# Graph layers of a four-layer network: transposes and value product in two stages, rows normalised on GpSimd, another order of steps where layers meet

## The chip, the cores and the metric

The kernel runs on one core of a Trainium2 chip. The metric is the device time of one execution in microseconds, as the median of several runs. All times below are microseconds.

## The reference

Sixteen batches of 512 nodes with 128 features, and one 0/1 adjacency of 512 x 512 for each batch, go through four graph layers. Each layer normalises its input over the features, takes the positive part, and adds its result to the input.

```python
h = relu(layernorm(x)); x = x + L0(h, adj)   # masked attention, 4 heads, then a layernorm with gamma, beta
h = relu(layernorm(x)); x = x + L1(h, adj)   # graph attention, softmax over columns
h = relu(layernorm(x)); x = x + L2(h, adj)   # scores by kind of edge, sigmoid
h = relu(layernorm(x)); x = x + L3(h, adj)   # graph attention, softmax over rows

def L1(h, adj):                              # L3 is the same but for the axis of the softmax
    Wh = h @ W
    e = leaky_relu((Wh @ a1)[:, :, None] + (Wh @ a2)[:, None, :], 0.2)
    att = softmax(where(adj > 0, e, -9e15), axis=2)
    return elu(att @ Wh)
```

## The kernel before

X, the 16 batches of rows, stays in SBUF from start to end; each layer adds to it in place. A batch is four tiles of 128 nodes. Each layer is a pipeline over the batches: in step t of a layer, the stage with lag k works on batch t − k. Each engine has its own program, and all of them walk the list ORDER (L1323) of pairs (layer, step), so the order of the list is the order of the work on each engine and, in a step, the order of the statements in that engine's `step`. Layer 0 is `layer0` (names att_), layers 1 and 3 are `graph_attention` with last_layer False and True (names gat_, the semaphores of the two apart), layer 2 is `layer2` (names kinds_). Engines are told apart as the profile does: PE is TensorE, DVE VectorE, ACT ScalarE, POOL GpSimd, SP SyncE.

A batch goes through a graph layer so. In stage 0 VectorE takes the moments of its rows, GpSimd makes scale and shift of them (norm.on_pool, L109), and VectorE applies them at the end of its step (normalise, L790, apply_on_dve, L130), which gives xn. In stage 1 TensorE transposes xn into psE (L946), ScalarE takes the positive part to SBUF (hT, rectify, L898), and TensorE makes from hT the row of terms psR (L974) and the projected rows psW (L979), which ScalarE copies to wh (L906). VectorE makes the mask `away` (L809). In stage 2 VectorE adds psR and away to four tiles of scores with their maximum (L746), ScalarE adds the own term under the leaky function (rises, L855), then peak, ntop (the negative maximum, VectorE, L762), and four exponentials with their sums (L876). In stage 3 VectorE inverts the sums (L775) and GpSimd scales (L710): in layer 1 the probabilities, 512 wide, in layer 3 the projected rows, 128 wide. In layer 1 the probabilities must then be transposed: TensorE writes psT in two buffers of one tile of probabilities each (L958), ScalarE copies tiles 0 and 2 to probT (L883), VectorE tiles 1 and 3 (L768). Then TensorE makes the value product psO (weighed, L1001), which a row of the trace counts as x32. The stage after, VectorE negates (neg), ScalarE exponentiates (expneg), VectorE makes elu (L787), and GpSimd adds it to X (L715). The next value product waits for elu, which reads psO.

In layer 1 the transposes, their copies and the value product are all in the step of lag 4, and elu has lag 5. In layer 3 the product has lag 3 and elu lag 4. Buffers: three of wh in layer 3 and four in layer 1, one probT. ScalarE's step in both graph layers is: (layer 1: copy of tile 0), leaky tile 0, hT, leaky tiles 1 to 3, peak, (layer 1: copy of tile 2), expneg, the exponentials with the copy of wh between them.

In ORDER the first layer ends while the second begins, and so on: (1, 0) and (1, 1) come between (0, 17) and (0, 18), the first three steps of the kinds layer among the last five of layer 1, and the first two of layer 3 before and behind (2, 17). GpSimd and SyncE walk the same list; the masks of the next batch are fetched by DMAs from GpSimd's queue (L724), and the rows of the output leave by SyncE's.

## Time and profile before

| | |
|---|---|
| median of 3 runs | 1122.77 (1118.08 to 1124.04) |
| profiled execution | 1122.35, of which the span of instructions 1120.5 |
| busy share of the span | PE 79%, PEld 61%, DVE 74%, ACT 68%, POOL 52% |
| mean granted clock of TensorE | 0.968 |
| mean DMA rate | 55 GB/s |

The shares are means over stages with different limits: layer 0 takes the first 451 or so, layer 1 runs alone from about 500 to 610, the kinds layer from about 665 to 966, layer 3 from about 998 to 1097. So the table says which engine is busy, and not what a change in one stage is worth; that is read from the timelines of that stage. In a timeline a row is an instruction or several like ones in a row: its start, the time it took, engine, line, operation, output and inputs, how many, and in brackets how long the engine had been idle before and what ended that.

### The profile page before, as it was taken

How to read it: one execution, taken by the hardware profiler on the slowest of the kernel's cores; microseconds unless marked ns; L12 is line 12 of the kernel's file. 1: busy time of each engine (PE TensorE's matmuls, PEld its weight loads, DVE VectorE, ACT ScalarE, POOL GpSimd, SP SyncE). 2: the span in 40 equal slices, each digit the busy share in tenths (PEclk: the TensorE clock that was granted, in tenths of full speed). 3: DMA queues.
4: the chain of work that ended last, by engine and by line, in shares of the span. 5: the costliest groups of instructions: out<-in, count | busy, mean ns of one | idle time of the engine just before them, and what ended most of it. 6: DMA issues, size and time to landing. Idle time of an engine off the chain costs nothing. (4 is left out here: it accounts for less than half of the span.)

```text
span 1120.5 us, 20990 instructions
## 1 busy us (share of the span) xinstructions
PE 890.8 (79%) x6118; PEld 677.9 (61%) x6148; DVE 823.6 (74%) x2476; ACT 767.1 (68%) x1685; POOL 582.1 (52%) x884
## 2 busy tenths in 40 slices
PE   2678888888887888567787678998989898777775
PEld 1455555555555556356666666777777777556664
DVE  2467767777666677578888349888888988779993
ACT  1577777878777788377877737666675655288885
POOL 3114444444444423575665567676767675144553
PEclk9999999999999999789999879999999999889999
DMA  6444443444443422233332211121212120001011
GB/s 151 96 90 96 93 94 85 86 85 88 96 94 79 104 69 51 38 58 49 47 57 39 38 19 20 21 38 20 38 19 39 20 39 1 1 11 38 29 32 45
DMA packets 61505, 62.02 MB, mean 55 GB/s; under 512 B 7632, under 2 KB 48592, under 8 KB 61264
## 3 DMA queue, kind: packets, MB, share of 16 engines
q0 software_dynamic: 25344, 25.17, 15.8%
q1 hardware_dynamic: 36048, 35.52, 12.2%
q8 instruction: 50, 0.82, 0.3%
q14 instruction: 63, 0.52, 0.2%
HBM read 56.46 MB, written 4.19 MB: 54 GB/s over the span
## 5 line engine op out<-in xcount | busy, mean ns | idle before, releaser
L416 ACT ACTIVATE att_prob<-att_score,att_low 128x512 f32<-128x512 f32 x256 | 183.9, 720 | 90.9 <-DVE att_low L296 90.9
L508 PE MATMUL att_psT<-all_kept,att_prob 128*128 128x128 f32 x1024 | 164.3, 284 | 39.0 <-ACT att_prob L416 39.0
L508 PEld LDWEIGHTS att_psT<-all_kept,att_prob 128*128 128x128 f32 x1024 | 116.5, 142 | 107.6 <-ACT att_prob L416 82.4
L296 DVE CUSTOM_DVE_ANT_0 att_score<-att_psS,att_away 128x512 f32<-128x512 f32 x256 | 169.1, 678 | 1.9 <-issue 1.9
L1116 DVE COPY_PREDICATED kinds_chosen<-kinds_is_kind,kinds_psS 128x256 f32<-128x256 uint16 x384 | 135.2, 441 | 41.9 <-PE kinds_psS L1254 39.8
L493 PE MATMUL att_psS<-att_ks,att_qs 96*128 96x512 f32 x256 | 114.4, 478 | 34.8 <-DVE att_low L296 12.5
L1252 PE MATMUL kinds_psS<-kinds_hhi,kinds_ahi 128*128 128x512 f32 x256 | 115.4, 451 | 2.8 <-DVE kinds_chosen L1116 1.0
L425 ACT ACTIVATE att_probT<-att_psT 128x512 f32<-128x512 f32 x192 | 112.6, 587 | 3.3 <-PE att_psT L508 1.3
L1254 PE MATMUL kinds_psS<-kinds_hhi,kinds_alo 128*128 128x512 f32 x256 | 100.5, 393 | 0.0
L855 ACT ACTIVATE gat_leaky<-gat_score,gat_wh 128x512 f32<-128x512 f32 x128 | 84.7, 714 | 23.0 <-DVE gat_top L746 11.6
L1253 PE MATMUL kinds_psS<-kinds_hlo,kinds_ahi 128*128 128x512 f32 x256 | 99.9, 390 | 0.0
L113 POOL TENSOR_SCALAR att_post_var<-att_post_mv 128x4 f32<-128x4 f32 x16 | 3.1, 193 | 180.7 <-DVE att_post_mv L102 180.5
L876 ACT ACTIVATE gat_prob<-gat_leaky,gat_ntop 128x512 f32<-128x512 f32 x128 | 90.8, 714 | 1.3 <-DVE gat_ntop L762 1.3
L1088 POOL TENSOR_TENSOR kinds_alo<-kinds_haT,kinds_ahi 128x512 fp32r<-128x512 f32 x64 | 88.9, 1388 | 5.3
L1001 PE MATMUL gat_psO<-gat_wh,gat_probT 128*128 128x128 f32 x512 | 66.8, 293 | 27.3 <-DVE gat_elu L787 26.4
L1163 ACT ACTIVATE kinds_chosen<-kinds_psS 128x512 f32<-128x512 f32 x64 | 38.3, 599 | 68.3 <-remote 47.3
L1001 PEld LDWEIGHTS gat_psO<-gat_wh,gat_probT 128*128 128x128 f32 x512 | 63.8, 206 | 30.6 <-DVE gat_elu L787 29.5
L746 DVE CUSTOM_DVE_ANT_0 gat_score<-gat_psR,gat_away 128x512 f32<-128x512 f32 x128 | 81.5, 677 | 0.0
L715 POOL TENSOR_TENSOR all_x<-all_x,gat_elu 128x512 f32<-128x512 f32 x32 | 41.4, 1294 | 72.5 <-DVE gat_elu L787 72.5
L493 PEld LDWEIGHTS att_psS<-att_ks,att_qs 96*128 96x128 f32 x256 | 48.5, 194 | 50.5 <-issue 24.7
L1001 PE MATMUL gat_psO<-gat_whs,gat_prob 128*128 128x128 f32 x512 | 61.3, 278 | 21.5 <-DVE gat_elu L787 21.5
L1001 PEld LDWEIGHTS gat_psO<-gat_whs,gat_prob 128*128 128x128 f32 x512 | 58.4, 192 | 24.4 <-DVE gat_elu L787 24.4
(135 smaller groups left out, 2182.8 us busy)
## 6 DMA issues: line engine op xcount, KB each, us to landing
all_adj<-in_adj POOLq DMA_DIRECT2D x48, 512.0 KB, 5.7
att_qs<-att_qhi SPq DMA_DIRECT2D x128, 64.0 KB, 3.6
att_ks<-att_khi SPq DMA_DIRECT2D x128, 64.0 KB, 2.0
all_x<-in_x SPq DMA_DIRECT2D x16, 256.0 KB, 3.0
att_qs<-att_qlo SPq DMA_DIRECT2D x64, 64.0 KB, 2.3
att_ks<-att_klo SPq DMA_DIRECT2D x64, 64.0 KB, 2.0
out<-all_x SPq DMA_DIRECT2D x16, 256.0 KB, 2.3
att_rows<-in_rows SPq DMA_DIRECT2D x1, 1024.0 KB, 5.5
```

The lines of the kernel that those rows point to most:

```text
L296: nc.vector.tensor_tensor_reduce(score[:, hd, :], psS[:, hd, :], away[:, b.par, nt * NODES:(nt + 1) * NODES], 1.0, FAR, ALU.add, ALU.min, ...
L416: nc.scalar.activation(prob[:, g % 2, hd, :], score[:, hd, :], ACT.Exp, bias=low[:, g % 2, hd:hd + 1], scale=-1.0, accum_out=total[:, b.pa ...
L425: nc.scalar.activation(probT[:, nt // 2, :, hd, (nt % 2) * P:(nt % 2 + 1) * P], psT[:, hd % 2, :, :], ACT.Copy).then_inc(s["probT_act"], 1)
L493: nc.tensor.matmul(psS[:, hd, :], qs[:, b.par, hd, nt * P:(nt + 1) * P], ks[:, b.par, hd, :], start=True, stop=True).then_inc(s["score_psu ...
L508: last = nc.tensor.transpose(psT[:, hd % 2, mt, :], prob[:, g % 2, hd, mt * P:(mt + 1) * P], c["ident"])
L876: nc.scalar.activation(prob[:, n % DEEP, t, :], leaky[:, t, :], ACT.Exp, bias=ntop[:, n % 2, t:t + 1], accum_out=total[:, n % 2, t:t + 1]) ...
L1001: last = nc.tensor.matmul(psO[:, t * DIM:(t + 1) * DIM], weights, values, start=(mt == 0), stop=(mt == TILES - 1))
L1088: nc.gpsimd.tensor_tensor(alo[:, b1.par, kd, :], haT[:], ahi[:, b1.par, kd, :].bitcast(F32), ALU.subtract).then_inc(s["alo_ready"], 1)
L1116: nc.vector.copy_predicated(chosen[:, t % 2, halves[i]], is_kind[:, kind - 2, cols[i]], psS[kind - 1][:, halves[i]]).then_inc(s["score_tak ...
L1252: nc.tensor.matmul(psS[kd][:], ahi[:, b.par, kd, cols], hi, start=True, stop=False)
L1253: nc.tensor.matmul(psS[kd][:], ahi[:, b.par, kd, cols], lo, start=False, stop=False)
L1254: last = nc.tensor.matmul(psS[kd][:], alo[:, b.par, kd, cols], hi, start=False, stop=kd > 0)
```

## The change

Four things are changed. In the attention layer GpSimd's spread of the reciprocals stands ahead of the post-norm instead of behind its application. In layer 1 the transposes and their copies stay at lag 4 (now TURN) and the value product goes to lag 5, with two buffers of probT and five of wh, so that the layer has one step more; VectorE's two copies move within its step, and so do ScalarE's. In both graph layers GpSimd applies the norm, not VectorE, and ScalarE takes hT first. In ORDER the steps where layers meet stand otherwise. Places in SBUF move with it, and two waits of the kinds layer on the layer ahead (take_first, gates).

```diff
@@ -248,6 +248,12 @@
     def on_pool(pool):
         def step(found):
             b0, _, _, b3, b4 = found
+            if b3:
+                pool.wait_ge(s["rtotal_ready"], b3.n + 1)
+                if b3.n >= 1:
+                    pool.wait_ge(s["share_psum"], b3.n)
+                nc.gpsimd.tensor_scalar(spread[:], rtotal[:].unsqueeze(3).broadcast_to([P, TILES, HEADS, HDIM]),
+                                        1.0, 1.0, ALU.mult, ALU.mult).then_inc(s["spread_ready"], 1)
             if b4:
...
@@ -256,12 +262,6 @@
...
-            if b3:
-                pool.wait_ge(s["rtotal_ready"], b3.n + 1)
-                if b3.n >= 1:
-                    pool.wait_ge(s["share_psum"], b3.n)
-                nc.gpsimd.tensor_scalar(spread[:], rtotal[:].unsqueeze(3).broadcast_to([P, TILES, HEADS, HDIM]),
-                                        1.0, 1.0, ALU.mult, ALU.mult).then_inc(s["spread_ready"], 1)
...
@@ -630,17 +630,19 @@
...
-    WEIGH = 3 if last_layer else 4
+    TURN = 4
+    WEIGH = 3 if last_layer else 5
     ELU = WEIGH + 1
     LAGS = ELU + 1
-    DEEP = WEIGH - 1
+    DEEP = 2 if last_layer else 3
+    KEEP = WEIGH
...
@@ -648,13 +650,13 @@
...
     else:
-        probT = k.sb("probT", [P, TILES, NODES])
+        probT = k.sb("probT", [P, 2, TILES, NODES])
...
@@ -726,6 +728,11 @@
...
             if b0:
                 norm.on_pool(nc, pool, b0, s["xn_ready"], b0.n - 1)
+                if b0.n >= 2:
+                    pool.wait_ge(s["hT_psum"], b0.n - 1)
+                elif last_layer:
+                    pool.wait_ge(ahead["adjT_psum"], 4 * BATCH)
+                norm.apply_on_pool(nc, pool, xn[:, b0.par, :], x_tiles(X, b0), b0).then_inc(s["xn_ready"], 1)
             if b3:
                 scale(b3.n)
...
@@ -763,9 +770,9 @@
...
         def evacuate(n, t):
             dve.wait_ge(s["probT_psum"], 4 * n + t + 1)
-            if n >= 1:
-                dve.wait_ge(s["pv_done"], n)
-            nc.vector.tensor_copy(probT[:, :, t * P:(t + 1) * P], psT[:, t % 2, :, :]
+            if n >= 2:
+                dve.wait_ge(s["pv_done"], n - 1)
+            nc.vector.tensor_copy(probT[:, n % 2, :, t * P:(t + 1) * P], psT[:, t % 2, :, :]
                                   ).then_inc(s["probT_dve"], 1)
...
@@ -786,13 +793,6 @@
...
-        def normalise(b):
-            if b.n >= 2:
-                dve.wait_ge(s["hT_psum"], b.n - 1)
-            elif last_layer:
-                dve.wait_ge(ahead["adjT_psum"], 4 * BATCH)
-            norm.apply_on_dve(nc, dve, xn[:, b.par, :], x_tiles(X, b), b).then_inc(s["xn_ready"], 1)
...
@@ -810,8 +810,8 @@
...
         def step(found):
-            b0, b1, b2, b3 = found[0], found[1], found[2], found[3]
-            weigh, last = found[WEIGH], found[ELU]
+            b0, b1, b2, b3, last = found[0], found[1], found[2], found[3], found[ELU]
+            turn = None if last_layer else found[TURN]
...
@@ -821,26 +821,25 @@
...
             if b2:
                 masked_scores(b2.n, 1)
+            if turn:
+                evacuate(turn.n, 1)
+            if b2:
                 masked_scores(b2.n, 2)
                 masked_scores(b2.n, 3)
             if b3:
                 reciprocals(b3.n)
             if b2:
                 summits(b2.n)
-            if weigh and not last_layer:
-                evacuate(weigh.n, 1)
             if last:
                 negatives(last.n)
+            if turn:
+                evacuate(turn.n, 3)
             if b2:
                 negated(b2.n)
             if b1:
                 mask(b1)
-            if weigh and not last_layer:
-                evacuate(weigh.n, 3)
             if last:
                 elus(last.n)
-            if b0:
-                normalise(b0)
...
@@ -901,26 +900,27 @@
...
-            if n >= DEEP + 1:
-                act.wait_ge(s["prob_ready" if last_layer else "pv_done"], (4 if last_layer else 1) * (n - DEEP))
-            nc.scalar.activation(wh[:, n % (DEEP + 1), :, :], psW[:, :, 0:DIM + 1], ACT.Copy
+            if n >= KEEP:
+                act.wait_ge(s["prob_ready" if last_layer else "pv_done"], (4 if last_layer else 1) * (n - KEEP + 1))
+            nc.scalar.activation(wh[:, n % KEEP, :, :], psW[:, :, 0:DIM + 1], ACT.Copy
...
         def step(found):
-            b1, b2, weigh, last = found[1], found[2], found[WEIGH], found[ELU]
-            if weigh and not last_layer:
-                evacuate(weigh.n, 0)
+            b1, b2, last = found[1], found[2], found[ELU]
+            turn = None if last_layer else found[TURN]
+            if b1:
+                rectify(b1.n)
+            if turn:
+                evacuate(turn.n, 0)
             if b2:
                 rises(b2.n, 0)
-            if b1:
-                rectify(b1.n)
-            if b2:
                 rises(b2.n, 1)
+            if turn:
+                evacuate(turn.n, 2)
+            if b2:
                 rises(b2.n, 2)
                 rises(b2.n, 3)
                 peaks(b2.n)
-            if weigh and not last_layer:
-                evacuate(weigh.n, 2)
             if last:
                 exp_of_negatives(last.n)
...
@@ -996,18 +996,19 @@
...
         def step(found):
             b1, weigh = found[1], found[WEIGH]
+            turn = None if last_layer else found[TURN]
             if b1:
                 rows_to_columns(b1)
-            if weigh and not last_layer:
-                transpose_probs(weigh.n)
+            if turn:
+                transpose_probs(turn.n)
             if b1:
                 project(b1.n)
             if weigh:
@@ -1157,14 +1159,16 @@
...
             u = 4 * b.n + t
+            if u == 0:
+                act.wait_ge(ahead["pv_done"], BATCH)
...
         def gates(b, t):
-            if b.n == 0 and t == 0:
-                act.wait_ge(ahead["pv_done"], BATCH)
+            if b.n == 1 and t == 0:
+                act.wait_ge(ahead["x_updated"], BATCH)
             act.wait_ge(s["leaky_ready"], 4 * b.n + t + 1)
...
@@ -1320,8 +1324,8 @@
...
-ORDER = ([(0, t) for t in range(18)] + [(1, 0), (1, 1), (0, 18), (1, 2), (0, 19)]
-         + [(1, t) for t in range(3, 17)] + [(2, 0), (1, 17), (2, 1), (1, 18), (1, 19), (2, 2), (1, 20)]
+ORDER = ([(0, t) for t in range(17)] + [(1, 0), (0, 17), (1, 1), (0, 18), (1, 2), (0, 19)]
+         + [(1, t) for t in range(3, 16)] + [(1, 16), (2, 0), (1, 17), (1, 18), (2, 1), (1, 19), (1, 20), (2, 2), (1, 21)]
          + [(2, t) for t in range(3, 17)] + [(3, 0), (2, 17), (3, 1), (2, 18)] + [(3, t) for t in range(2, 20)])
...
```

ScalarE, one step of the last layer in mid course: in before (gat_hT is the transposed rows, gat_leaky the leaky pass over one tile of scores):

```order
L855 ACTIVATE gat_leaky<-gat_score,gat_wh 128x512
L898 ACTIVATE gat_hT<-gat_psE 128x512
L855 ACTIVATE gat_leaky<-gat_score,gat_wh 128x512 x3
L862 ACTIVATE gat_peak<-gat_summit 128x4
L890 ACTIVATE gat_expneg<-gat_neg 128x512
```

And the same step on ScalarE now:

```order
L897 ACTIVATE gat_hT<-gat_psE 128x512
L854 ACTIVATE gat_leaky<-gat_score,gat_wh 128x512 x4
L861 ACTIVATE gat_peak<-gat_summit 128x4
L889 ACTIVATE gat_expneg<-gat_neg 128x512
L875 ACTIVATE gat_prob,gat_total<-gat_leaky,gat_ntop 128x512 x2
```

hT has moved ahead of the first leaky pass, and all four passes stand behind it.

VectorE, the second half of one step of layer 1 in mid course, before (ISA is the score pass and the read of its maximum; gat_summit, gat_ntop, gat_away and gat_elu as above):

```order
L746 ISA gat_score,gat_top<-gat_psR,gat_away 128x512
L746 ISA gat_top 128x1
L775 RECIPROCAL gat_rtotal<-gat_total 128x4
L755 TENSOR_TENSOR gat_summit<-gat_top,gat_wh 128x4
L768 COPY gat_probT<-gat_psT 128x4x128
L781 TENSOR_SCALAR gat_neg<-gat_psO 128x512
L762 TENSOR_SCALAR gat_ntop<-gat_peak 128x4
L809 TENSOR_SCALAR gat_away<-all_adj 128x2048
L768 COPY gat_probT<-gat_psT 128x4x128
L787 SCALAR_TENSOR_TENSOR gat_elu<-gat_expneg,gat_psO 128x512
L130 TENSOR_SCALAR gat_xn<-all_x,gat_norm_rstd,gat_norm_shift 128x128 x4
```

And the same on VectorE now:

```order
L775 COPY gat_probT<-gat_psT 128x4x128
L753 ISA gat_score,gat_top<-gat_psR,gat_away 128x512
L753 ISA gat_top 128x1
L753 ISA gat_score,gat_top<-gat_psR,gat_away 128x512
L753 ISA gat_top 128x1
L782 RECIPROCAL gat_rtotal<-gat_total 128x4
L762 TENSOR_TENSOR gat_summit<-gat_top,gat_wh 128x4
L788 TENSOR_SCALAR gat_neg<-gat_psO 128x512
L775 COPY gat_probT<-gat_psT 128x4x128
L769 TENSOR_SCALAR gat_ntop<-gat_peak 128x4
L809 TENSOR_SCALAR gat_away<-all_adj 128x2048
L794 SCALAR_TENSOR_TENSOR gat_elu<-gat_expneg,gat_psO 128x512
```

The first copy stands two scores ahead of the reciprocals, the second ahead of ntop, and xn is gone from behind elu.

TensorE, where layer 1 meets the kinds layer, before (gat_psO is the value product, gat_psT the transposes, kinds_psH and kinds_psA the transposes of the kinds layer's first steps):

```order
L1001 MATMUL gat_psO<-gat_wh,gat_probT 128x128 x16
L1299 MATMUL kinds_psH<-all_kept,kinds_h_new 128x128 x4
L1270 MATMUL kinds_psA<-all_ident_bf,all_adj 128x128 x16
L958 MATMUL gat_psT<-all_kept,gat_prob 128x128 x16
L1001 MATMUL gat_psO<-gat_wh,gat_probT 128x128 x16
L958 MATMUL gat_psT<-all_kept,gat_prob 128x128 x16
L1001 MATMUL gat_psO<-gat_wh,gat_probT 128x128 x16
L1299 MATMUL kinds_psH<-all_kept,kinds_h_new 128x128 x4
```

And TensorE at the same place now:

```order
L958 MATMUL gat_psT<-all_kept,gat_prob 128x128 x16
L1001 MATMUL gat_psO<-gat_wh,gat_probT 128x128 x16
L1303 MATMUL kinds_psH<-all_kept,kinds_h_new 128x128 x4
L1274 MATMUL kinds_psA<-all_ident_bf,all_adj 128x128 x16
L958 MATMUL gat_psT<-all_kept,gat_prob 128x128 x16
L1001 MATMUL gat_psO<-gat_wh,gat_probT 128x128 x32
L1303 MATMUL kinds_psH<-all_kept,kinds_h_new 128x128 x4
```

The transposes of batch 14 stand ahead of the kinds step, and the last two value products in a row with no transposes between them.

## Rows read from the trace of the kernel before

**Rows 1.** Chain that ended last (page, part 4), by engine and line.
```profile
DVE gat_xn L130 2%; DVE gat_score L746 2%; PE gat_psO L1001 1%; DVE gat_norm_parts L94 1%; ACT gat_leaky L855 1%; DVE gat_away L809 1%; DVE gat_elu L787 0%; DVE gat_norm_mv L102 0%; ACT gat_peak L862 0%; PE gat_psR L974 0%; PE gat_psW L979 0%; DVE gat_top L746 0%; POOLq L1340 0%; POOL all_x L715 0%; ACT gat_expneg L890 0%
```

**Rows 2.** Timeline, TensorE, last layer: start, us, engine, line, operation, count, [idle before].
```profile
1031.96 3.84 PE L1001 MATMUL gat_psO<-gat_whs,gat_prob 128*128 128x128 f32 x32 [1.30 <-DVE gat_elu L787]
1035.63 0.60 PE L946 MATMUL gat_psE<-all_kept,gat_xn 128*128 128x128 f32 x4
```

**Rows 3.** Timeline, ScalarE, same step of the last layer.
```profile
1035.35 0.72 ACT L855 ACTIVATE gat_leaky<-gat_score,gat_wh 128x512 f32<-128x512 f32 x1 [1.02 <-issue]
1036.27 0.60 ACT L898 ACTIVATE gat_hT<-gat_psE 128x512 f32<-128x512 f32 x1 [0.20 <-PE gat_psE L946]
1036.76 1.94 ACT L855 ACTIVATE gat_leaky<-gat_score,gat_wh 128x512 f32<-128x512 f32 x3
1038.60 0.19 ACT L862 ACTIVATE gat_peak<-gat_summit 128x4 f32<-128x4 f32 x1
```

**Rows 4.** Timeline, VectorE, same step of the last layer.
```profile
1031.22 0.68 DVE L787 SCALAR_TENSOR_TENSOR gat_elu<-gat_expneg,gat_psO 128x512 f32<-128x512 f32 x1
1031.82 2.07 DVE L130 TENSOR_SCALAR gat_xn<-all_x,gat_norm_rstd,gat_norm_shift 128x128 f32<-128x128 f32 x4
...
1038.82 0.17 DVE L762 TENSOR_SCALAR gat_ntop<-gat_peak 128x4 f32<-128x4 f32 x1 [0.65 <-ACT gat_peak L862]
...
1039.50 0.68 DVE L787 SCALAR_TENSOR_TENSOR gat_elu<-gat_expneg,gat_psO 128x512 f32<-128x512 f32 x1
```

**Rows 5.** Timeline, TensorE, one step of the first graph layer.
```profile
547.79 3.84 PE L1001 MATMUL gat_psO<-gat_wh,gat_probT 128*128 128x128 f32 x32 [1.68 <-DVE gat_elu L787]
551.47 0.60 PE L946 MATMUL gat_psE<-all_kept,gat_xn 128*128 128x128 f32 x4
551.90 1.04 PE L958 MATMUL gat_psT<-all_kept,gat_prob 128*128 128x128 f32 x8
```

**Rows 6.** Timeline, ScalarE, same step of the first graph layer.
```profile
552.54 0.60 ACT L883 ACTIVATE gat_probT<-gat_psT 128x512 f32<-128x512 f32 x1 [2.50 <-PE gat_psT L958]
553.03 0.71 ACT L855 ACTIVATE gat_leaky<-gat_score,gat_wh 128x512 f32<-128x512 f32 x1
553.65 0.59 ACT L898 ACTIVATE gat_hT<-gat_psE 128x512 f32<-128x512 f32 x1
```

**Rows 7.** Timeline, VectorE, same step of the first graph layer.
```profile
556.88 0.68 DVE L768 COPY gat_probT<-gat_psT 128x512 f32<-128x512 f32 x1
```

**Rows 8.** Timeline, GpSimd, same step of the first graph layer.
```profile
553.39 2.70 POOL L710 TENSOR_SCALAR gat_prob<-gat_prob,gat_rtotal 128x512 f32<-128x512 f32 x4
```

**Rows 9.** Timeline, TensorE: value products with a long idle before them.
```profile
506.11 3.84 PE L1001 MATMUL gat_psO<-gat_wh,gat_probT 128*128 128x128 f32 x32 [1.91 <-DVE gat_elu L787]
...
620.74 5.46 PE L1001 MATMUL gat_psO<-gat_wh,gat_probT 128*128 128x128 f32 x32 [1.91 <-DVE gat_elu L787]
...
1104.43 3.84 PE L1001 MATMUL gat_psO<-gat_whs,gat_prob 128*128 128x128 f32 x32 [2.37 <-DVE gat_elu L787]
```

**Rows 10.** Timeline, VectorE, as the first graph layer starts.
```profile
493.71 0.67 DVE L762 TENSOR_SCALAR gat_ntop<-gat_peak 128x4 f32<-128x4 f32 x1 [1.43 <-ACT gat_peak L862]
```

**Rows 11.** Timeline, GpSimd, at the same time.
```profile
491.67 2.69 POOL L710 TENSOR_SCALAR gat_prob<-gat_prob,gat_rtotal 128x512 f32<-128x512 f32 x4
```

**Rows 12.** Timeline, TensorE, where two layers meet.
```profile
455.76 1.11 PE L946 MATMUL gat_psE<-all_kept,gat_xn 128*128 128x128 f32 x4 [4.76 <-DVE gat_xn L130]
...
648.84 1.09 PE L958 MATMUL gat_psT<-all_kept,gat_prob 128*128 128x128 f32 x4 [2.21 <-DVE gat_probT L768]
...
657.11 1.04 PE L958 MATMUL gat_psT<-all_kept,gat_prob 128*128 128x128 f32 x8
...
661.04 3.84 PE L1001 MATMUL gat_psO<-gat_wh,gat_probT 128*128 128x128 f32 x32 [1.39 <-DVE gat_elu L787]
```

**Rows 13.** Timeline, VectorE, where the kinds layer meets the last.
```profile
952.82 1.98 DVE L130 TENSOR_SCALAR gat_xn<-all_x,gat_norm_rstd,gat_norm_shift 128x128 f32<-128x128 f32 x4 [2.08 <-POOL gat_norm_shift L123]
```

**Rows 14.** Busy time by stretch: length, PE, PEld, DVE, ACT, POOL, granted clock, DMA, GB/s.
```profile
620.00:625.00 5.00, 4.26 (x24) 4.27 (x25) 4.46 (x20) 3.96 (x12) 3.82 (x7) 0.67 0.02 3
```

More of the change, by code:

```diff
@@ L625, in graph_attention @@
 def graph_attention(nc, ctx, c, X, adj, adj_got, adj_in, w, codes, out, ahead, last_layer):
-    WEIGH = 3 if last_layer else 4
+    TURN = 4
+    WEIGH = 3 if last_layer else 5
     ELU = WEIGH + 1
     LAGS = ELU + 1
-    DEEP = WEIGH - 1
+    DEEP = 2 if last_layer else 3
+    KEEP = WEIGH
     k = Build(nc, ctx, "gat3" if last_layer else "gat1", c["arena"])
-    k.at(64 if last_layer else 144)
+    k.at(64 if last_layer else 143.25)
     xn = k.sb("xn", [P, 2, ROW])
@@ L642, in graph_attention @@
         k.at(72)
-    wh = k.sb("wh", [P, DEEP + 1, TILES, DIM + 1])
+    wh = k.sb("wh", [P, KEEP, TILES, DIM + 1])
     k.at(80 if last_layer else 0)
@@ L650, in graph_attention @@
         whs = k.sb("whs", [P, 2, TILES, DIM])
-        k.at(160)
     else:
-        probT = k.sb("probT", [P, TILES, NODES])
+        probT = k.sb("probT", [P, 2, TILES, NODES])
+    k.at(159.75)
     neg = k.sb("neg", [P, ROW])
@@ L656, in graph_attention @@
     elu = k.sb("elu", [P, ROW])
-    k.at(143.5 if last_layer else 142.75)
+    k.at(142.75)
     norm = Norm(k, "norm", c)
@@ L682, in own @@
     def own(n, t):
-        return wh[:, n % (DEEP + 1), t, DIM:DIM + 1]
+        return wh[:, n % KEEP, t, DIM:DIM + 1]
     def on_sp(sp):
@@ L706, in scale @@
                 if last_layer:
-                    out_, in_ = whs[:, n % 2, t, :], wh[:, n % (DEEP + 1), t, 0:DIM]
+                    out_, in_ = whs[:, n % 2, t, :], wh[:, n % KEEP, t, 0:DIM]
                 else:
@@ L754, in summits @@
                 dve.wait_ge(s["peak_ready"], n)
-            nc.vector.tensor_tensor(summit[:], top[:], wh[:, n % (DEEP + 1), :, DIM], ALU.add
+            nc.vector.tensor_tensor(summit[:], top[:], wh[:, n % KEEP, :, DIM], ALU.add
                                     ).then_inc(s["summit_ready"], 1)
@@ L880, in evacuate @@
             act.wait_ge(s["probT_psum"], 4 * n + t + 1)
-            if n >= 1:
-                act.wait_ge(s["pv_done"], n)
-            nc.scalar.activation(probT[:, :, t * P:(t + 1) * P], psT[:, t % 2, :, :], ACT.Copy
+            if n >= 2:
+                act.wait_ge(s["pv_done"], n - 1)
+            nc.scalar.activation(probT[:, n % 2, :, t * P:(t + 1) * P], psT[:, t % 2, :, :], ACT.Copy
                                  ).then_inc(s["probT_act"], 1)
@@ L998, in weighed @@
                     cols = slice(t * P, (t + 1) * P)
-                    weights = prob[:, n % DEEP, mt, cols] if last_layer else probT[:, mt, cols]
-                    values = whs[:, n % 2, mt, :] if last_layer else wh[:, n % (DEEP + 1), mt, 0:DIM]
+                    weights = prob[:, n % DEEP, mt, cols] if last_layer else probT[:, n % 2, mt, cols]
+                    values = whs[:, n % 2, mt, :] if last_layer else wh[:, n % KEEP, mt, 0:DIM]
                     last = nc.tensor.matmul(psO[:, t * DIM:(t + 1) * DIM], weights, values,
@@ L1036, in layer2 @@
     haT = k.sb("haT", [P, NODES])
-    k.at(144)
-    alpha = k.sb("alpha", [P, 2, TILES, NODES])
+    k.at(143.25)
     chosen = k.sb("chosen", [P, 2, NODES])
     leaky = k.sb("leaky", [P, 2, NODES])
-    k.at(143.25)
+    k.at(151.5)
+    alpha = k.sb("alpha", [P, 2, TILES, NODES])
+    k.at(142)
     norm = Norm(k, "norm", c)
```

2 lines of the change are left out of this document (1 added, 1 removed).

## The prediction

> **What bounds the kernel now.** I read the chain of waits first, then the timelines of the engines for one step of each graph layer, then the stretches in which two layers meet. The chain charges the row normalisation on VectorE (gat_xn) with more than any other group [rows 1]. That invites the conclusion that taking it off VectorE shortens every step. The timelines say otherwise.
>
> In the last graph layer the loop that repeats is this: elu on VectorE, value product on TensorE, transpose of the rows (psE) behind it, hT and three leaky passes and the peak on ScalarE, ntop, away and the next elu on VectorE. From rows: elu 1031.22 to product 1031.96, .74; to psE 1035.63, 3.67; to hT 1036.27, .64; to the three leaky passes 1036.76, .49; to the peak 1038.60, 1.84, and ntop 1038.82, .22; and over ntop and away to elu 1039.50, .68. Sum 8.28, which is exactly the distance of the two elus [rows 2 to 4]. gat_xn (1031.82, 2.07) is not in the loop: VectorE has it done long before it idles .65 for the peak [rows 4]. And the first leaky pass (1035.35) is not either: ScalarE does it in the gap before psE is ready, and hT then still has .20 to wait [rows 3].
>
> In the first graph layer one step takes (620.74 − 506.11) / 11 = 10.42 [rows 9]. Its loop has the same members and three more: the eight transposes of probabilities that begin before psE has left [rows 5], the copy of psT on ScalarE with one leaky pass ahead of hT [rows 6], and a copy of psT on VectorE between away and elu, .6 of the loop (556.88, .68 with what overlaps) [rows 7]. gat_xn comes after that elu and is not in the loop either.
>
> **The change part by part.**
>
> *ScalarE's order, last layer.* hT now stands ahead of all four leaky passes. The leaky pass that used ScalarE's gap comes behind hT, on the loop: .61 more ((1038.60 − 1036.76) / 3, as the passes overlap [rows 3]). Step 8.28 + .61 = 8.89, twelve steps from the first elu to the last: **+7.3**. Bounds: 0, if hT were late enough for nothing to fit ahead of it (it isn't, its idle is .20), and +8.6 with the pass at its own .72, twelve times.
>
> *Two stages and the new order, first layer.* The loop without any disturbance: .74 + 3.67 + .64 (to hT) + .49 hT + .49 copy + .61 + .61 leaky + .49 copy + .61 + .61 leaky + .22 peak to ntop + .68 = 9.87; .55 less than 10.42. But look at GpSimd. Its scaling of the probabilities takes 2.70 in four passes of .675 [rows 8], as soon as VectorE has the reciprocals. VectorE's copy of psT now stands between the second and third score, and waits for the eight transposes, which end .43 + 1.04 after psE starts [rows 5], that is 5.9 after elu; copy and two scores at .6 each bring the reciprocals to about 7.8, and scaling runs from 8.05 to 10.75. In the kernel before, ntop came after it. Now ntop falls due at 9.18 and away at 9.26, in the middle. The trace has one such meeting: ntop at 493.71 took .67, not .17, and ended as the scaling that began at 491.67 and took 2.69 ended [rows 4, 10, 11]. I let ntop wait for the end of the pass that runs (9.40) and away for that of the next (10.08), plus .54 to .60: elu at 10.5 to 10.6, a step of 10.55. Over the ten steps from first to eleventh elu **+1.3**. Bounds: −5.5 (ten times −.55, no meeting) and +7.8 (both lose a whole pass beyond this, 11.2).
>
> The Trainium skill ("SBUF — State Buffer", Who interferes with whom) says that VectorE and GpSimd share one pair of ports under an exclusive lock, and that copies and tensor_scalar operations between SBUF tiles can take it while the loser stands still for a whole instruction. By that rule all of the saved .55 a step goes, as in the +1.3; with no lock the term is −5.5. The trace agrees so far, by the .67 of ntop.
>
> *Rows normalised on GpSimd.* VectorE loses 2.07 a step, GpSimd gains four passes that I price by the whole scaling, 2.70 at most (its tiles are four times as large). VectorE's gain is off both loops: 0. GpSimd has the room, its passes need only be ready for the next step's psE. If GpSimd were late, psE would be: up to 2.70 a step, which I give no weight, because psE wants them only in the next step.
>
> *Spread ahead of the post-norm, attention layer.* It waits for the reciprocals either way, and the four post-norm passes come behind it; nothing on SyncE's queue is passed. 0, bounds −2 and +2.
>
> *Attention and first graph layer meet.* TensorE stands 4.76 for the first xn [rows 12]. With step 0 of the graph layer ahead of attention's step 17 that wait goes. But the layer has one more step in the pipeline before its first elu, and GpSimd then has post-norm chains, row norms and xn back to back. I come to **−1.6** at the first elu, between −4.8 (all of the wait) and +5.8 (one step of 10.55 less the wait).
>
> *First graph layer and kinds layer meet.* Before, TensorE's program has the kinds step (psH, psA) ahead of the transposes of batches 14 and 15; after, those of 14 stand ahead of it and the last two products follow each other. So the waits inside the transposes of 14 go (1.43 and 2.21, the latter at 648.84), and of the 3.93 from the transposes of 15 to the product (657.11 to 661.04) about 2.0 stays for the chain from the product before over neg, expneg and elu [rows 12]: −1.9. Together **−5.5**; bounds +2 (nothing goes and one product is at the slower clock, below) and −9 (3.5 more, if the codes too come earlier).
>
> *Kinds and last layer meet.* VectorE waits 2.08 for the norm and does xn in 1.98 ahead of the last choose [rows 13]; both go to GpSimd. TensorE holds the second choose back, so not all 4.06 is gained: **−2.6** (0 to −4.1).
>
> *The clock.* This is the term that decides. The longer steps leave TensorE idle longer between the projection and the value product: in the last layer 1.30 [rows 2] + .61 = 1.91, in the first about 2.15 (1.68 before [rows 5], more because the projection is earlier and elu later). The trace before has five idles of 1.9 to 3.0 ahead of this product: 1.91 at 506.11, product 3.84; 1.91 at 620.74, product 5.46, at granted clock .67 in 620 to 625; 2.37 at 1104.43, product 3.84 [rows 9, 14]; and two more of these two kinds that are not shown, 3.00 with 5.47 and 2.17 with 3.84. Two of five were followed by a stretch at the lower of the two levels (1.2, not 2.4 GHz), each for 5.46 − 3.84 = 1.62 on the loop. All steps with idle 1.67 to 1.69 kept 3.84. After the change 11 + 12 = 23 steps have an idle of 1.9 or more: 23 × .4 × 1.62 = **+14.9**. Bounds 0 and 23 × 1.62 = +37.
>
> *Sum.* 7.3 + 1.3 − 1.6 − 5.5 − 2.6 + 14.9 = +13.8 on the profiled execution, whose time is 1122.35 (span 1120.5 and 1.85 around it), .4 under the median of the three runs. 1136.
>
> **The rivals.**
>
> A, the clock holds. The idles of 2.17 and 2.37 near the end, at full clock, speak for it; 620.74 speaks against it. Then +13.8 − 14.9 = −1.1: 1121, no change that can be told.
>
> B, GpSimd and VectorE don't meet and the clock holds. The scaling would have to begin .9 later or two passes earlier; nothing in the order says so, but GpSimd's own new work, if it is late, shifts the scaling behind away. Then the first layer's term is −5.5 in place of +1.3: 1122.35 − 7.9 = 1114, faster. It decides from the point where ntop starts more than .1 before or after a pass.
>
> C, the meeting is worse: ntop and away each lose a whole pass, step 11.2, idle 2.8 and the clock as forecast: +7.8 in place of +1.3, 1142.6.
>
> D, xn was on the loop after all, as the chain of waits has it: then 23 × 2.07 = 47.6 would be gained, 1075. The sums of 8.28 leave no room for it.
>
> **How the numbers follow.** The forecast with falls of the clock .52, A .22, B .15, C .09, D .02. The measurement can't tell less than .5% (5.6) from no change. Faster (under 1117.2): B and D and a fifth of A, .21. Same (1117.2 to 1128.4): the rest of A and the cases of the forecast with fewer than five falls, .22. Slower: .57. The likeliest case by itself reaches from 1126 (3 falls) to 1146 (16 falls); with the others the range that leaves out two in ten is 1113 to 1146.
>
> **What would show it.** Right: elu to elu 8.9 in the last layer, with four leaky passes in a row behind hT; 10.5 to 10.6 in the first, with ntop above .3 or away starting late under the scaling; some of the value products at 5.4, with a granted clock under 1 in these stages; the kinds layer's first product about 6 earlier than before, less what the falls cost. Wrong: products of 3.84 throughout (A), a step of 9.9 in the first layer (B), or a last layer at 8.3, which would mean that hT isn't what the loop waits for.

## The result and the profile after

The changed kernel takes 1131.51 (median of 8 runs, 1127.5 to 1134.69), the one before 1122.86 (8 runs): ratio 1.0084, 95% interval [1.006, 1.0107]. That is slower by 8.7, or .8%, where 13 was forecast. The profiled execution takes 1131.59, span 1129.8, mean granted clock .954 (.968 before).

Where the time went is read by cutting both spans at the same five instructions of TensorE: attention's last score product, the value products of batch 1 and batch 11 of the first graph layer, the kinds layer's first product, the value product of batch 1 of the last layer. The marks of after, from TensorE's timeline:

```profile
442.44 0.48 PE L493 MATMUL att_psS<-att_ks,att_qs 96*128 96x512 f32 x1
...
502.87 3.84 PE L1001 MATMUL gat_psO<-gat_wh,gat_probT 128*128 128x128 f32 x32 [1.50 <-DVE gat_elu L794]
...
602.02 3.84 PE L1001 MATMUL gat_psO<-gat_wh,gat_probT 128*128 128x128 f32 x32 [1.50 <-DVE gat_elu L794]
...
652.24 0.48 PE L1256 MATMUL kinds_psS<-kinds_hhi,kinds_ahi 128*128 128x512 f32 x1
...
983.14 3.84 PE L1001 MATMUL gat_psO<-gat_whs,gat_prob 128*128 128x128 f32 x32 [1.92 <-DVE gat_elu L794]
```

| stretch | before | after | difference |
|---|---|---|---|
| start to attention's last score product | 445.94 | 442.44 | −3.5 |
| from there to product 1 of the first graph layer | 60.17 | 60.43 | +.3 |
| ten steps of that layer | 104.20 | 99.15 | −5.05 |
| to the kinds layer's first product | 54.76 | 50.22 | −4.5 |
| to product 1 of the last layer | 333.76 | 330.90 | −2.9 |
| to the end | 121.67 | 146.66 | +25.0 |
| span | 1120.5 | 1129.8 | +9.3 |

The first row is no effect: over the profiles of this study in which attention is the same code, its last score product stands anywhere from 439.8 to 449.1. So the stretches are compared, not the spans. The two rows that name the kinds layer vary from profile to profile too, by 1.2 to 2.3 where the code is the same; the part on why the prediction was right comes back to them.

The last layer loses 25.0. One step of it on TensorE, ScalarE and VectorE, which answers to [rows 2 to 4]:

```profile
1032.49 5.47 PE L1001 MATMUL gat_psO<-gat_whs,gat_prob 128*128 128x128 f32 x32 [1.91 <-DVE gat_elu L794]
```

```profile
1038.43 0.60 ACT L897 ACTIVATE gat_hT<-gat_psE 128x512 f32<-128x512 f32 x1 [3.57 <-PE gat_psE L946]
1038.92 2.54 ACT L854 ACTIVATE gat_leaky<-gat_score,gat_wh 128x512 f32<-128x512 f32 x4
```

```profile
1031.76 0.68 DVE L794 SCALAR_TENSOR_TENSOR gat_elu<-gat_expneg,gat_psO 128x512 f32<-128x512 f32 x1
...
1041.60 0.17 DVE L769 TENSOR_SCALAR gat_ntop<-gat_peak 128x4 f32<-128x4 f32 x1 [2.91 <-ACT gat_peak L861]
...
1042.28 0.68 DVE L794 SCALAR_TENSOR_TENSOR gat_elu<-gat_expneg,gat_psO 128x512 f32<-128x512 f32 x1
```

ScalarE stands 3.57 with nothing to do (1.94 in a step whose product takes 3.84) and then makes four leaky passes in a row. Steps with a product of 3.84 take 8.89 (982.40 to 991.29), those with 5.47 take 10.52 (the elus above). Thirteen products stand behind an idle of 1.91 or 1.92, and ten of them take 5.46 or 5.47. (The expectations below count nine of twelve: they put the thirteenth, at 1104.51, to the drain, the last steps, in which no new batch comes in.) Of the last two, behind 2.17, one takes 5.41:

```profile
1104.51 5.46 PE L1001 MATMUL gat_psO<-gat_whs,gat_prob 128*128 128x128 f32 x32 [1.91 <-DVE gat_elu L794]
...
1112.14 5.41 PE L1001 MATMUL gat_psO<-gat_whs,gat_prob 128*128 128x128 f32 x32 [2.17 <-DVE gat_elu L794]
```

The eleven slow products take 17.8 more than 3.84 each. Without that the last stretch would be 128.8, and 7.2 of the 25.0 are left for the longer step. The busy time by stretch (length, PE, PEld, DVE, ACT, POOL, granted clock, DMA share, GB/s) puts the two graph layers side by side:

```profile
540.00:550.00 10.00, 8.11 (x64) 7.10 (x63) 7.01 (x26) 8.02 (x19) 8.68 (x15) 1.00 0.38 56
1030.00:1040.00 10.00, 7.40 (x44) 6.54 (x43) 5.73 (x22) 6.43 (x16) 6.00 (x13) 0.83 0.09 28
```

The first layer gains. Its step is 9.90, TensorE's idle 1.50, and no product of the ten steps is slow. Here are the rows of VectorE and of GpSimd where the forecast saw them meet, against [rows 7, 8, 10, 11]:

```profile
557.70 0.69 DVE L775 COPY gat_probT<-gat_psT 128x512 f32<-128x512 f32 x1 [2.99 <-PE gat_psT L958]
...
560.96 0.22 DVE L769 TENSOR_SCALAR gat_ntop<-gat_peak 128x4 f32<-128x4 f32 x1
561.08 0.68 DVE L809 TENSOR_SCALAR gat_away<-all_adj 128x2048 bf16<-128x2048 bf16 x1
```

```profile
559.80 3.19 POOL L712 TENSOR_SCALAR gat_prob<-gat_prob,gat_rtotal 128x512 f32<-128x512 f32 x4 [0.80 <-DVE gat_rtotal L782]
```

ntop and away fall inside the scaling, as forecast (9.18 after elu at 551.78: 560.96). But VectorE pays only .05 (.22, not .17). GpSimd pays: its scaling takes 3.19, not 2.70, and in these ten steps no instruction waits for it.

### The profile page after: what moved, and what is told of

The parts are those of the page before. It is cut to its first block and busy times, and to the rows that moved or that the text cites. A ratio compares the mean times of both kernels' runs of the same rounds, so it can differ in the third digit from the quotient of the medians.

```text
span 1129.8 us, 20986 instructions
## 1 busy us (share of the span) xinstructions
PE 902.3 (80%) x6118; PEld 691.9 (61%) x6148; DVE 777.8 (69%) x2348; ACT 767.3 (68%) x1685; POOL 644.7 (57%) x1012
## 5 line engine op out<-in xcount | busy, mean ns | idle before, releaser
L255 POOL TENSOR_SCALAR att_spread<-att_rtotal 128x512 f32<-128x512 f32 x16 | 10.0, 624 | 198.6 <-DVE att_rtotal L318 198.6
L1001 PE MATMUL gat_psO<-gat_whs,gat_prob 128*128 128x128 f32 x512 | 80.2, 331 | 29.2 <-DVE gat_elu L794 29.2
L1001 PEld LDWEIGHTS gat_psO<-gat_whs,gat_prob 128*128 128x128 f32 x512 | 77.4, 243 | 32.1 <-DVE gat_elu L794 32.1
```

The lines of the kernel that those rows point to most:

```text
L1001: last = nc.tensor.matmul(psO[:, t * DIM:(t + 1) * DIM], weights, values, start=(mt == 0), stop=(mt == TILES - 1))
```

## The experiments

My theory after the result: ScalarE's order alone makes the last layer's step .61 longer; the longer idle ahead of the value product then brings most of them to the lower clock; xn is on no loop.

**One leaky pass first.** The changed kernel, last layer only:

```diff
+            early = 1 if last_layer else 0
+            if b2:
+                for t in range(early):
+                    rises(b2.n, t)
             if b1:
                 rectify(b1.n)
...
             if b2:
-                rises(b2.n, 0)
-                rises(b2.n, 1)
+                for t in range(early, 2):
+                    rises(b2.n, t)
...
```

> The changed kernel, with one leaky pass ahead of hT in the last layer again, as before the change; all else stays changed. My theory: ScalarE's order alone lengthens the last layer's step (8.89 against 8.28) and with it the idle ahead of the value product (1.91 against 1.30), after which the clock falls. Then the step is 8.28, the products take 3.84 but for the drain, and the time is 1131.5 - 7.3 (twelve steps) - 14.7 (nine slow products of 1.63) = 1109.5, down to 1107 if the two slow products of the drain go too. Rival one: the clock falls for another reason (GpSimd's new work, or the kinds layer ending earlier); then only the 7.3 come back, 1124. Rival two: the leaky pass costs nothing and the layer is long because of something else: 1131.

Measured 1109.48, as my theory had it, ratio to before .9887 [.9824, .9951].

```profile
1027.68 3.84 PE L1005 MATMUL gat_psO<-gat_whs,gat_prob 128*128 128x128 f32 x32 [1.30 <-DVE gat_elu L794]
```

Step 8.28, idle 1.30, all products of the loop 3.84; only one in the drain is slow (5.33). From product 1 to the end it takes 123.1, not 146.7. One statement of ScalarE's order costs the change 22, and the changed kernel without it is faster than before, by 1.1%.

**Idle filled.** The order stays changed, TensorE gets something to do:

```diff
+            if b1 and weigh and last_layer and weigh.n >= 1:
+                for t in range(TILES):
+                    nc.tensor.matmul(psI[:, t * DIM:(t + 1) * DIM], c["ident"], c["ident"], start=True, stop=True)
             if weigh:
                 weighed(weigh.n)
```

> The changed kernel; in each step of the last layer TensorE also does four products of 128x128 into a free bank between the projection and the value product (their result is used by nothing). ScalarE's order stays changed. My theory: the step stays 8.89, but the idle is some 0.9 shorter and the clock holds, so only the slow products go: 1131.5 - 14.7 = 1116.8, or 1113.6 without those of the drain. Rival: the products are slow for another reason than the idle ahead of them: 1131.5, or more by the four products.

Measured 1119.25, ratio .9951 [.9924, .9978], between my 1116.8 and the rival's 1131.5 and nearer to mine; last stretch 132.2.

```profile
1024.36 3.84 PE L1003 MATMUL gat_psO<-gat_whs,gat_prob 128*128 128x128 f32 x32 [1.02 <-DVE gat_elu L796]
...
1031.18 1.06 PE L1018 MATMUL gat_psI<-all_kept 128*128 128x128 f32 x8
```

The step is still 8.89 (1024.36 to 1033.25), and all thirteen products ahead of the drain take 3.84; the two in the drain, which nothing fills, take 5.47 and 5.43. TensorE's granted clock is 1.00 from 988 to 1100, where it was .87 over the same steps of the changed kernel (982 to 1112). Less what slow products take above 3.84, the last stretch is 121.7 with one leaky pass first, 129.0 here and 128.8 in the changed kernel. So of the 23.5 between the changed kernel and the one with one pass first, 7.2 are the order itself (12 x .61 = 7.3) and 16.3 the clock. In this layer the slow products come with the idle ahead of them and go when it is filled, with GpSimd's new work left in place.

**hT first, in the kernel before.**

```diff
-            if b2:
+            if b2 and not last_layer:
                 rises(b2.n, 0)
             if b1:
                 rectify(b1.n)
+            if b2 and last_layer:
+                rises(b2.n, 0)
```

> The kernel before, with hT ahead of all four leaky passes in the last layer, and nothing else of the change. My theory: 12 x .61 = 7.3 from the loop, and half to three quarters of the products at 5.46: 1122.9 + 7.3 + 10 x 1.62 = 1146, between 1140 and 1150. Rival, that the long last layer needs xn on GpSimd as well: 1123 to 1130.

Measured 1150.05, ratio 1.0227 [1.0174, 1.0281], at the far end of the range; last stretch 148.3, twelve slow products.

```profile
1026.03 5.47 PE L1003 MATMUL gat_psO<-gat_whs,gat_prob 128*128 128x128 f32 x32 [1.92 <-DVE gat_elu L787]
```

With xn on VectorE this stretch loses 26.7, in the changed kernel 25.0, so xn on GpSimd has no part in it.

**Three leaky passes first**, in the changed kernel (the loop of the first experiment over tiles 0 to 2).

> The changed kernel, with three leaky passes ahead of hT and one behind it in the last layer. With xn off VectorE the four scores are ready 4.1 after elu, ScalarE is free from 3.1 on and psE is ready at 5.1. My theory: two more passes leave the loop than before the change, step 8.28 - 2 x .61 = 7.06, where TensorE's own sequence (product, psE, wait for hT, projection: 7.0) comes level; the idle is near nothing and the clock holds. Time 1131.5 - 12 x (8.89 - 7.1) - 14.7 to -17.9 = 1092 to 1095. Rival: the scores or their waits hold ScalarE ahead of hT, and the step is 8.3 or more: 1107 or above.

Measured 1096.89, ratio .9755 [.9709, .9802], a little above my 1092 to 1095 and far from the rival.

```profile
1025.93 1.94 ACT L854 ACTIVATE gat_leaky<-gat_score,gat_wh 128x512 f32<-128x512 f32 x3
1028.37 0.60 ACT L897 ACTIVATE gat_hT<-gat_psE 128x512 f32<-128x512 f32 x1 [0.50 <-PE gat_psE L950]
```

```profile
1024.08 3.81 PE L1005 MATMUL gat_psO<-gat_whs,gat_prob 128*128 128x128 f32 x32 [0.51 <-POOL gat_whs L712]
...
1031.19 3.81 PE L1005 MATMUL gat_psO<-gat_whs,gat_prob 128*128 128x128 f32 x32 [0.16 <-DVE gat_elu L794]
```

Three passes fit ahead of hT with .50 to spare. This may be where xn on GpSimd pays in the last layer: with it on VectorE the scores would come some 2.0 later, by the length of xn, and the gap held one pass [rows 3, 4]. That is argued, not shown: three passes first with xn on VectorE was not run. The step alternates between 7.11 and 7.46, since every other time the product waits for GpSimd's scaling.

**xn on VectorE again**, in the changed kernel:

```diff
-                norm.apply_on_pool(nc, pool, xn[:, b0.par, :], x_tiles(X, b0), b0).then_inc(s["xn_ready"], 1)
...
             if last:
                 elus(last.n)
+            if b0:
+                normalise(b0)
```

> The changed kernel with xn applied by VectorE again, behind elu, in both graph layers; stages, orders and ScalarE's order stay changed. My theory: xn is off both loops, since VectorE waits 2.99 a step for the transposes in the first graph layer and 2.91 for the peak in the last; steps stay 9.90 and 8.89 and the slow products stay. Only where layers meet VectorE is late again: 2.9 at the last layer, 0 to 3.2 at the first. 1131.5 + 2.9 to 6.1 = 1134 to 1138. Rival, that xn was on the loop (as the chain of waits of before has it): 23 x 2.07 = 47.6 more, 1179.

Measured 1145.95, ratio 1.0208 [1.0174, 1.0243]: outside the range, far from the rival. The steps are 9.92 and 8.89 and eleven products are slow, as expected; VectorE does xn (2.06) and still waits 2.90 for the peak:

```profile
1031.54 2.06 DVE L130 TENSOR_SCALAR gat_xn<-all_x,gat_norm_rstd,gat_norm_shift 128x128 f32<-128x128 f32 x4
...
1040.79 0.17 DVE L764 TENSOR_SCALAR gat_ntop<-gat_peak 128x4 f32<-128x4 f32 x1 [2.90 <-ACT gat_peak L865]
```

By stretches its profile (span 1139.5) is 2.0 longer from the kinds layer's first product to product 1 of the last layer, of which 1.4 stand ahead of the last layer's first transposes. It is 2.1 longer where the kinds layer begins: a third slow product there, which three other profiles have with xn on GpSimd (52.2 to 52.5, against 52.3 here and 50.2 in the changed kernel). Where attention ends it is 0 longer (60.46). The other 5.6 is attention's scatter (448.04). By the medians the difference is 14, and its profiled execution was the fastest of its runs, so most of that 14 can't be placed and stays open. What is shown is that in the changed kernel the steps don't depend on where xn is done.

**The list of steps as before** in the changed kernel (ORDER as in the diff's removed lines, with (1, 20) ahead of (2, 2) and (1, 21) behind it).

> The changed kernel with the list of steps as before where attention and the first graph layer meet and where that meets the kinds layer, with the one step more that the two stages need. My theory: the gains at these two places (3.2 at the first elu, 4.5 up to the last value product of the layer) come from the list, but for about 1.9 that the two stages give: 1131.5 + 3.2 + 2.6 to 4.5 = 1137 to 1139. Rival: they come from xn on GpSimd, and the list moves nothing: 1131.5.

Measured 1143.33, ratio 1.0191 [1.0148, 1.0234], above my 1137 to 1139.

```profile
460.16 1.11 PE L946 MATMUL gat_psE<-all_kept,gat_xn 128*128 128x128 f32 x4 [5.97 <-POOL gat_xn L138]
```

From attention's last score product to product 1 it takes 69.4, not 60.4: the list is worth 9.0 there, and pays for the one step more that the two stages bring. Where the kinds layer begins it is worth nothing (49.7 against 50.2), other than I thought.

**One stage again** (WEIGH 4, and with it four buffers of wh; one probT; copies and list as changed, (1, 21) left out):

```diff
-    WEIGH = 3 if last_layer else 5
+    WEIGH = 3 if last_layer else 4
...
-        probT = k.sb("probT", [P, 2, TILES, NODES])
+        probT = k.sb("probT", [P, 1, TILES, NODES])
```

> The changed kernel with the transposes and the value product of the first graph layer in one stage and one buffer again; the places of the copies in VectorE's and ScalarE's steps, xn on GpSimd and the list of steps stay changed (the list less the one step). My theory: the .52 a step come from the places of the copies, because the copies wait for the transposes, which end 5.9 after elu, and by then the product that frees the one buffer has long ended (4.6): the step stays 9.90. The last two products have the transposes between them again (+1.9), and the layer has one step less: 1126 to 1134. Rival: the two stages give the .52; then the step is 10.42 and the time 1136 or more.

Measured 1134.26, ratio 1.0112 [1.0078, 1.0145], at the upper end of my range; it can't be told from the changed kernel's 1.0084.

```profile
520.73 3.84 PE L1001 MATMUL gat_psO<-gat_wh,gat_probT 128*128 128x128 f32 x32 [1.49 <-DVE gat_elu L794]
```

The step stays 9.90 (520.73 to 530.62). So the .52 a step need no second stage, and not xn on GpSimd either (9.92 with it on VectorE): what is left are the new places of the copies and of hT, which were not tried apart. The second stage gives 6.0 away at the start (54.4 against 60.4) and gains 2.6 where the kinds layer begins (52.8 against 50.2, two slow products in each) and 2.2 from there to product 1 of the last layer.

**The spread alone**, in the kernel before (the six lines moved as in the diff).

> The kernel before, with GpSimd's spread of the reciprocals ahead of the post-norm in the attention layer, and nothing else of the change. My theory: the spread waits for the reciprocals either way; 0, at most 3 either way: 1120 to 1126. Rival: that the attention layer of the changed kernel ended 3.5 earlier in its profile (442.4 against 445.9) is the spread's doing: 1119.4 or below.

Measured 1120.62, ratio .9986 [.9954, 1.0019]; attention's last score product at 448.3. No effect.

**xn on GpSimd alone**, in the kernel before (the diff's lines for GpSimd added, normalise removed).

> The kernel before, with xn applied by GpSimd in both graph layers, and nothing else of the change. My theory: steps stay 10.42 and 8.28, since xn is on neither loop, and GpSimd has the room; 2.0 are gained where the kinds layer meets the last: 1121, between 1119 and 1123. Rival, that the chain of waits is right and xn is on the loop: 1122.9 - 47.6 = 1075.

Measured 1129.27, ratio 1.0066 [1.0033, 1.0099]: slower, and neither expectation holds. Rows of VectorE, GpSimd and TensorE in the first graph layer:

```profile
538.10 0.29 DVE L767 TENSOR_SCALAR gat_ntop<-gat_peak 128x4 f32<-128x4 f32 x1 [1.92 <-ACT gat_peak L865]
```

```profile
535.67 2.70 POOL L710 TENSOR_SCALAR gat_prob<-gat_prob,gat_rtotal 128x512 f32<-128x512 f32 x4
```

```profile
561.27 5.47 PE L1004 MATMUL gat_psO<-gat_wh,gat_probT 128*128 128x128 f32 x32 [2.01 <-DVE gat_elu L792]
```

xn delays the scaling to 6.7 after elu (528.98), so that it ends (538.37) behind ntop's due time, and ntop takes .29: step 10.52 (10.42 before), idle 2.0, and one product at the lower clock, over the ten steps together 2.5. Where attention ends GpSimd's xn stands ahead of its post-norm: 62.8, not 60.2. This part alone loses; with the list of steps and the copies moved it doesn't (the kernel with xn on VectorE again is the slower one).

**Three leaky passes first in both graph layers.** In the first layer VectorE makes all four scores ahead of its copies and ntop ahead of the second; in the last GpSimd scales ahead of xn:

```diff
...
+            if b2:
+                for t in range(3):
+                    rises(b2.n, t)
             if b1:
                 rectify(b1.n)
...
             if b2:
-                rises(b2.n, 0)
-                rises(b2.n, 1)
+                rises(b2.n, 3)
+                peaks(b2.n)
             if turn:
                 evacuate(turn.n, 2)
-            if b2:
-                rises(b2.n, 2)
-                rises(b2.n, 3)
-                peaks(b2.n)
...
```

> The changed kernel with three leaky passes ahead of hT in both graph layers; in the first, VectorE does all four scores ahead of its copies of psT and ntop ahead of the second copy, in the last, GpSimd scales ahead of xn. My theory: the last layer's step goes from 7.1 to 7.5 (three leaky passes first alone) to 7.1 throughout, -2; in the first layer ScalarE and VectorE would allow 8.5, but GpSimd's own sum (update 1.27, mask fetch .84, norm 1.9, xn 1.73, scaling 2.7 to 3.2) is 8.4 to 8.9, so the step is 8.9 and 10 steps give 10: 1096.9 - 12 = 1085. Rival: GpSimd, which waits while VectorE has the ports, becomes the bound at 9.5 or more: 1091 or above.

Measured 1089.33, ratio .9704 [.9657, .9751], between my 1085 and the rival's 1091. The steps are 9.01 and 7.14. Now GpSimd works without a pause in the first layer, and at their meeting both lose: VectorE's away takes 1.06 and not .68, on the loop, and GpSimd's scaling 3.12 and not 2.70.

```profile
537.00 1.06 DVE L812 TENSOR_SCALAR gat_away<-all_adj 128x2048 bf16<-128x2048 bf16 x1
```

```profile
536.17 3.12 POOL L712 TENSOR_SCALAR gat_prob<-gat_prob,gat_rtotal 128x512 f32<-128x512 f32 x4
```

**The drain filled**, on top of that: the four products of the second experiment, in the steps without `b1`.

> The fastest version so far (three leaky passes first in both graph layers), and in the last two steps of the last layer, when nothing else is left for TensorE, four products of 128x128 into a free bank ahead of the value product. My theory: the two products at 5.4 in the drain go to 3.84, -3.2 on the stretch from the last full step to the end. Rival: the products there are slow for something else than the idle of 2.17 ahead of them: no change in them.

One execution, 1080.39. Both products of the drain take 3.84 (5.47 and 5.42 without the filling), from the last full step's product (1056.30, 1059.84 without) to the end 22.3 instead of 25.5:

```profile
1062.51 3.84 PE L1004 MATMUL gat_psO<-gat_whs,gat_prob 128*128 128x128 f32 x32 [1.49 <-DVE gat_elu L799]
```

In the same execution the first layer's step was 8.63, by the same instructions: the scaling there began behind away, and neither lost (.68 and 2.70):

```profile
535.30 0.68 DVE L814 TENSOR_SCALAR gat_away<-all_adj 128x2048 bf16<-128x2048 bf16 x1
```

```profile
538.50 2.70 POOL L714 TENSOR_SCALAR gat_prob<-gat_prob,gat_rtotal 128x512 f32<-128x512 f32 x4
```

**The same kernel timed.**

> The version with the filled drain again, timed in rounds. Its one profile had a first-layer step of 8.63 with no meeting of GpSimd's scaling and VectorE's mask, while the same code of that layer had 9.01 in the profile of the version without the filled drain. My theory: which of the two patterns an execution falls into is set by where the engines stand as the layer starts, and varies: median between 1080 and 1086 (1089.3 less 3.2 for the drain, less 0 to 10 x .38 for the step, with the attention layer's scatter). Rival: the filled drain decides the pattern; then all executions lie near 1080.

Measured 1087.56, ratio .9678 [.9634, .9722], above my range and not near the rival's 1080. It is the lowest median of the study, but its interval overlaps that of the version without the filling. Its profile again has 8.63. Whether the filled drain sets that pattern or chance does is open.

## Why the prediction was right, and where it wasn't

*The last layer's order, +7.3:* right. 8.89 a step as worked out, 7.2 over the stretch, and the first three experiments show it from three sides.

*The clock, +14.9:* that longer idles bring slow products was right, the place and the share were not. I spread 23 idles over two layers with four in ten slow, which is 9.2 slow products (the last layer has 13 of these idles, not 12, and 16 falls make 1147, not 1146). Apart from the stretch that ends at the kinds layer, eleven came, all in the last layer: 10 of the 13 behind an idle of 1.91 or 1.92 (16.3) and one in the drain (1.6). In the ten steps of the first layer there were none. That 9.2 and eleven lie near each other is luck.

*GpSimd and VectorE meet, +1.3:* this step failed. "I let ntop wait for the end of the pass that runs (9.40) and away for that of the next": ntop waited .05, away nothing; GpSimd waited, .49 a scaling, off the loop. (The sum has a slip besides: 10.08 and .54 to .60 make 10.62 to 10.68, not 10.5 to 10.6.) The step was 9.90, my sum without a meeting (9.87), and the term −5.05, where rival B had −5.5. With the elu that early the idle was 1.50, not 2.15, so the mis-sized term took 11 idles out of the next. But an idle of the forecast's size would have brought few slow products here: with xn on GpSimd alone this layer had twelve idles of 1.90 to 2.44 and one slow product. To carry one share of slow products to both layers was wrong as well.

*Attention and first layer meet, −1.6:* +.3. Large parts cancel: the list gains 9.0, the second stage costs 6.0 at this place, and xn on GpSimd, in the kernel before, 2.7 (62.8 against 60.2).

*First layer and kinds layer, −5.5:* −4.5, but not for my reasons alone. Three products are slow in this stretch before (5.46, 5.47 and 5.97), two after:

```profile
612.27 6.13 PE L1001 MATMUL gat_psO<-gat_wh,gat_probT 128*128 128x128 f32 x32 [3.11 <-DVE gat_elu L794]
...
640.21 5.84 PE L1001 MATMUL gat_psO<-gat_wh,gat_probT 128*128 128x128 f32 x32 [1.38 <-DVE gat_elu L794]
...
648.21 3.84 PE L1001 MATMUL gat_psO<-gat_wh,gat_probT 128*128 128x128 f32 x32 [2.17 <-DVE gat_elu L794]
```

Less what they take above 3.84, the stretch is 49.4 before and 45.9 after. It is 45.9 to 46.4 in every profile with two stages, with xn on either engine and with either list, and 49.4 to 49.9 in every profile with one stage. So the second stage gives 3.5 to 3.9. The list, to which I gave the waits in the transposes of 14 (3.6), gives nothing. The other 1.1 is the clock, and by chance: with one leaky pass first, the idle filled, three passes first and xn on VectorE, where the code of this stretch is the same or moves only xn, the product at 648.21 is slow as well (5.36 to 5.41), and the stretch takes 52.2 to 52.5.

*Kinds and last layer, −2.6:* −2.9, near the forecast by luck. Only .7 of it lies ahead of the last layer's first transposes (298.75 before, 298.03 after). From there to product 1 it is 35.0 and 32.9, and the kernel with the spread alone, whose code is that of before here, takes 33.5: of the layer's first projections more or fewer run at the lower clock (the first psR takes 2.08 before, 1.13 there). *Spread, 0:* 0. *xn on a loop (D):* refuted by the steps of both experiments on xn. That xn's place is worth 0 to the whole kernel isn't shown: the 14 with xn on VectorE again are mostly unexplained.

So of the sum, +13.8, the stretches show +12.8 (the last layer 2.8 more than 7.3 and 14.9, the first 6.4 less, the three meetings 2.6 more); in this profile attention's scatter takes 3.5 of that, and between the medians 8.7 is left. The 4 between 12.8 and 8.7 can't be placed from one profile each. So the mechanism was right in its main part, the last layer; that the total came out near the forecast is in part luck, since the first layer's term was off by 6.4 one way, and the last layer and the meetings by 5.4 the other.

## What to carry to other kernels

An engine's instruction that is ready early is worth most in the gap ahead of the one that the loop waits for: with none, one and three of four equal passes ahead of hT the kernel took 1131.5, 1109.5 and 1096.9. A longer idle of TensorE can cost more by the clock than by itself; look at the duration of the product behind it before an order is changed, and if the idle must stay, fill it. Work that is on no loop shortened no step when it was moved to another engine by itself (1129.3 against 1122.1): look for an order that uses the time that it frees. And a stretch whose products run now at one clock and now at the other must be compared over several profiles, or less what the slow ones take.

## What the runs showed of the hardware

The idle ahead of the product does not decide the clock alone. In the last layer 10 of 13 products behind an idle of 1.91 or 1.92 were slow, and 10 or 11 of 13 in the four other profiles with that idle; in the first, with xn on GpSimd alone, 1 of 12 behind idles of 1.9 to 2.4. In the drain a product behind 2.37 or 2.38 took 3.84 in some profiles and 5.28 to 5.47 in others. In the last layer TensorE also stands .69 for hT in each step, and with one leaky pass first it does so too without a slow product; in the first layer its transposes fill that place but for .34 to .40. Whether that difference matters wasn't tried.

The Trainium skill ("SBUF — State Buffer", Who interferes with whom) lets the one that issues first keep the shared ports, and the other block. The runs agree, and show that who loses, and how much, depends on how the two engines stand to each other in the step: GpSimd's scaling took 3.19 and VectorE's ntop .22 in the changed kernel, away 1.06 and the scaling 3.12 with three leaky passes first, and by the same instructions of that layer .68 and 2.70 with the drain filled. The steps of these last two were 9.01 and 8.63.
